# Gate's exponential kept in its PSUM bank, the keys' bias loaded with the first columns, and half 1's norms ahead of the maxima's subtraction

## The chip, the cores and the metric

The kernel runs on the 8 cores of one Trainium2 chip. Each core works on one of the 8 sequences alone, with the same program. The time is the device time of the slowest core in microseconds (us). Each core has TensorE (matmuls, results in PSUM), VectorE, ScalarE, GpSimd (no access to PSUM here) and the sync engine, whose queue issues every transfer of this kernel. The engines run their own instruction lists in order and meet only in semaphores.

## What is computed

A decoder layer of three blocks, each on the layer norm of x and each added to x: a time mixing block (RWKV) whose weighted averages run over time, cross attention with a small MLP behind it, and a linear layer on values quantized to 8 bits. Cut to what matters here:

```python
K, V, R = (mix(x, tm) @ W.T for tm, W in ((tmk, Wk), (tmv, Wv), (tmr, Wr)))
# scan over time, per channel, with a running maximum pp for stability
p = maximum(pp, U + k);  e1 = exp(pp - p);  e2 = exp(U + k - p)
y = (e1 * aa + e2 * v) / (e1 * bb + e2)
x = x + (sigmoid(R) * y) @ Wo.T
q = layernorm(x) @ Wq + bq;  k = ctx @ xWk + bk;  v = ctx @ xWv + bv   # 16 heads of 32
out = softmax(q k^T / sqrt(32)) v
x = x + relu(out @ W1 + b1) @ W2 + b2
x = x + dequantized(quantized(layernorm(x)) @ weight_q) + bias
```

Per core x is 512 tokens by 512 channels in fp32, the context 77 tokens by 384.

## The kernel before

The 512 tokens are two halves h of 256, each of two groups of 128 tokens (SUB = 2, so groups g = 0 to 3; LAST = 3). In the time mixing block channels lie on partitions: 4 chunks d of 128 channels. A unit n (0 to 7) is one chunk of one half, n = 4h + d. `project(n)` makes K, V and R of a unit by 4 fp32 matmuls each, which the trace shows as 8 records each (24 a unit). They go to the four banks of `bank_s`: K and V of a unit to bank q = n % 2, R to bank 2 + q.

For a unit, VectorE runs `maxima` (a scan, line 583), `key_gaps` (589), `recurrence` (two scans, 603 and 606, and the denominator `den`, 611) and `quotient`. The quotient multiplies `den` by 1 + exp(-R), line 618 ("the gate" below), and takes the reciprocal, line 621. The exponential comes from ScalarE (`gate`, line 907), which writes it to `er` in SBUF. GpSimd forms differences and the numerator (1111 to 1137), and `rw`, numerator times reciprocal; for unit 7 VectorE does the last (627). `rw` is split in a high and a low part (`rw_hi`, ScalarE 919; `rw_lo`, VectorE 632) for `output(h)`, the product with Wo (327 to 329), which first does chunks 0 to 2 and then chunk 3.

`maxima(n + 1)` and `key_gaps(n + 1)` stand ahead of `recurrence(n)` on VectorE. After unit 7's last result come the attention's first steps and half 1's norms: `highest` (667, 671: maxima of the scores and the offset for the exponentials), `add_mixed` (642), `statistics` (551, 553, 542), the deviation by GpSimd (1086), `normalize` (558), `shift` (680: the scores of heads 8 to 15 less their maximum, into `prob`), `split_x` (652). ScalarE takes the exponentials of heads 0 to 7 from the bank (958) and then those of heads 8 to 15 from `prob` (962), for which it waits for `shift`. In its list this stands ahead of two rounds of W1's rows (912), and these ahead of `split_x(1)` (937), the copy of the transposed tokens:

```python
            exponentials(0, 0)
            act.wait_ge(wo_full, NS)
            round_weights(w1_raw, w1_hi, w1_loaded, W1_ORDER[2:], w1_hi_ready)
            split_x(1)
            exponentials(0, 1)
            bias_q(1)
            attention(0)
```

GpSimd makes the low parts of W1 (1161) in two pairs of two, four instructions a pair. `queries` (355 to 357) needs the split transposed tokens, `scores(h, s)` (374 to 376) all four banks of `bank_s`, and `attend` (387, 396) the probabilities. There is no scheduler: every list is in the order that is written.

Of the kernel before, what the change touches and what calls it, by code (L numbers as in the profile page):

```python
# [27 lines left out]
NC = C // P  # L28
# [49 lines left out]
def decoder(nc, a):  # L78
    with ExitStack() as ctx:
# [3 lines left out]
        def sem(name):  # L83
# [46 lines left out]
        (w2_hi, qscale, qbias), (k, v, er, eb, e2, sums, num, den) = overlay(  # L130
            nc, ctx, [("w2_hi", [P, NF, C], F32R), ("qscale", [P, C], F32), ("qbias", [P, C], F32)],
            [("k", unit, F32), ("v", unit, F32), ("er", unit, F32), ("eb", unit, F32),
# [93 lines left out]
        def _(sp):  # L226
            for g in range(SUB):
                sp.dma_start(x[:, g], a["x"][g * P:(g + 1) * P, :]).then_inc(x_loaded[g], 16)
            for dst, src in ((decay_log, "W"), (bonus, "U"), (tm, "tm")):
                sp.dma_start(dst[:], a[src]).then_inc(small_loaded, 16)  # L230
            sp.dma_start(ctxT[:], chunks(a["ctxT"])).then_inc(ctx_loaded, 16)
            sp.dma_start(wk[:], chunks(a["xWk"])).then_inc(ctx_loaded, 16)
            sp.dma_start(bk[:], a["bk"]).then_inc(ctx_loaded, 16)
# [34 lines left out]
        def _(pe):  # L268
# [17 lines left out]
            def project(n, which=(K, V, R)):  # L286
                h, d = n // NC, n % NC
                for m in which:
                    need(pe, copied[V if m == K else m], n - 1)
                    if h == 0:  # L290
                        pe.wait_ge(mix_loaded[m][d], 16)
                    for c in range(NC):
                        if d == 0:
                            pe.wait_ge(xm_ready[m], NC * h + c + 1)
                        last = nc.tensor.matmul(bank_unit(m, n % 2), w_mix[:, m, c, d * P:(d + 1) * P],  # L295
                                                xm[:, h, m, c, :], start=(c == 0), stop=(c == NC - 1))
                    last.then_inc(full[m], 1)

            def context_keys():
                pe.wait_ge(ctx_loaded, 48)  # L300
                for d in range(NC):
                    for c in range(ND):
                        last = nc.tensor.matmul(bank_r[1][:, d * M:(d + 1) * M], wk[:, c, d * P:(d + 1) * P], ctxT[:, c, :],  # L303
                                                start=(c == 0), stop=(c == ND - 1))
                last.then_inc(key_full, 1)
# [28 lines left out]
            def transposes(h):  # L334
                pe.wait_ge(xn_ready, NS + SUB * h + SUB)
                if h:
                    pe.wait_ge(aa_ready, UNITS)
# [22 lines left out]
            def scores(h, s):  # L360
                if s == 0:
                    pe.wait_ge(q_lo_ready, NC * h + NC)
                if (h, s) == (0, 0):
                    pe.wait_ge(keys_lo_ready, HC)
                    for m in (K, V, R):
                        pe.wait_ge(copied[m], UNITS)
# [144 lines left out]
            scores(0, 1)  # L511
            transposes(1)
            context_values(range(ND - 1, ND))
            queries(1)
# [24 lines left out]
        def _(dve):  # L539
# [72 lines left out]

            def quotient(n):
# [4 lines left out]
                nc.vector.scalar_tensor_tensor(out=den[:], in0=er[:, q], scalar=1.0, in1=den[:], op0=ALU.add, op1=ALU.mult  # L618
                                               ).then_inc(gated_ready, 1)
                dve.wait_ge(gated_ready, n + 1)  # L620
                nc.vector.reciprocal(den[:], den[:]).then_inc(inv_ready, 1)  # L621

            def last_result():

                dve.wait_ge(inv_ready, UNITS)
                dve.wait_ge(num_ready, UNITS)
                nc.vector.tensor_tensor(rw[:, HALVES - 1, NC - 1, :], num[:], den[:], ALU.mult).then_inc(rw_ready, 1)
# [189 lines left out]
            add_mixed(SUB)  # L817
            shift(0, 0)
            statistics(1, SUB)
            add_mixed(LAST)  # L820
            statistics(1, LAST)
            for g in range(SUB, NS):
                normalize(1, g)
            highest(0, 1)
            split_x(1)
# [40 lines left out]
        def _(act):  # L866
# [36 lines left out]
            def gate(n):  # L903
                q = n % 2
                act.wait_ge(full[R], n + 1)
                need(act, gated_ready, n - 1)
                nc.scalar.activation(er[:, q], bank_unit(R, q), ACT.Exp, scale=-1.0).then_inc(copied[R], 1)
# [13 lines left out]
            def copy_keys():  # L921
                act.wait_ge(key_full, 1)
                act.wait_ge(ctx_loaded, 48)
# [103 lines left out]
            act.wait_ge(small_loaded, 48)  # L1027
# [53 lines left out]
        def _(pool):  # L1081
# [137 lines left out]
            for g in range(SUB, NS):  # L1219
                deviations(1, g)  # L1220
            split_hidden_weights(range(2, 4))
# [66 lines left out]
```

## Time and profile before

| | us |
|---|---|
| median of 3 runs (lowest, highest) | 185.23 (184.82, 186.09) |
| the profiled execution | 185.51 |
| its span, slowest core (core 2) | 183.3 |
| spans of cores 0 to 7 | 179.2, 183.0, 183.3, 181.2, 180.6, 177.2, 176.7, 181.0 |
| busy on core 2: TensorE, VectorE, ScalarE, GpSimd | 161.8, 131.9, 93.0, 105.8 |

The span runs from the first to the last instruction of a core; some 2.2 us of the execution lie outside. Busy time says which engine has most to do; what an edit is worth is read from who waits for whom in the stretch that it touches. The profile's times below are of core 2, if no other is named.

### The profile page before, as it was taken

How to read it: one execution, taken by the hardware profiler on the slowest of the kernel's cores; microseconds unless marked ns; L12 is line 12 of the kernel's file. 1: busy time of each engine (PE TensorE's matmuls, PEld its weight loads, DVE VectorE, ACT ScalarE, POOL GpSimd, SP SyncE). 2: the span in 40 equal slices, each digit the busy share in tenths (PEclk: the TensorE clock that was granted, in tenths of full speed). 3: DMA queues.
4: the chain of work that ended last, by engine and by line, in shares of the span. 5: the costliest groups of instructions: out<-in, count | busy, mean ns of one | idle time of the engine just before them, and what ended most of it. 6: DMA issues, size and time to landing. Idle time of an engine off the chain costs nothing.

```text
span 183.3 us, 2797 instructions; the slowest of 8 cores (176.7 to 183.3 us)
## 1 busy us (share of the span) xinstructions
PE 161.8 (88%) x960; PEld 136.0 (74%) x960; DVE 131.9 (72%) x235; ACT 93.0 (51%) x242; POOL 105.8 (58%) x121
## 2 busy tenths in 40 slices
PE   6859999999946998898884999999999999999960
PEld 6659889888825687787542975999887589989550
DVE  2580189999999789999889985964666374009894
ACT  7243256297266108265194757969632748511510
POOL 1270677889367898486829996050831155323491
PEclk9999999999995799999999999999999999999998
DMA  4899989995000000002930020000000000000005
GB/s 118 173 300 262 260 206 274 222 290 223 4 0 0 0 0 0 0 0 76 383 116 0 0 63 2 0 4 0 0 0 0 4 0 0 4 0 0 0 19 210
DMA packets 13436, 14.71 MB, mean 80 GB/s; under 512 B 1776, under 2 KB 8688, under 8 KB 13424
## 3 DMA queue, kind: packets, MB, share of 16 engines
q1 hardware_dynamic: 13424, 14.56, 27.8%
q8 instruction: 7, 0.11, 0.3%
q14 instruction: 5, 0.04, 0.1%
HBM read 13.51 MB, written 1.05 MB: 79 GB/s over the span
## 4 chain that ended last, share of the span: by engine, by line
PE 47%; DVE 33%; issue 8%; DMA 4%; ACT 3%; SPq 2%; POOL 1%; DVEq 0%; POOLq 0%; ACTq 0%
PE bank_s L295 8%; PE bank_m L422 4%; DVE den L621 4%; PE bank_m L423 4%; PE bank_m L424 4%; DMA bk<-in_bk 4%; PE bank_r L462 4%; PE bank_r L461 4%; PE bank_r L460 4%; DVE den L618 3%; PE bank_r L303 3%; DVE sums L603 3%; DVE pp L583 3%; PE bank_s L396 2%; PE bank_s L387 2%
## 5 line engine op out<-in xcount | busy, mean ns | idle before, releaser
L295 PE MATMUL bank_s<-xm,w_mix 128*128 128x256 f32 x192 | 44.6, 393 | 0.0
L295 PEld LDWEIGHTS bank_s<-xm,w_mix 128*128 128x128 f32 x192 | 37.9, 199 | 5.4
L1175 POOL TENSOR_TENSOR h_lo<-ht,h_hi 128x512 fp32r<-128x512 f32 x8 | 10.6, 1329 | 18.5 <-ACT h_hi L999 18.3
L1086 POOL TENSOR_TENSOR rstd<-vareps,neghalf 128x1 f32<-128x1 f32 x12 | 8.0, 664 | 19.4 <-DVE vareps L542 19.4
L422 PE MATMUL bank_m<-oT_hi,w_hi 128*128 128x256 f32 x64 | 18.3, 285 | 0.0
L424 PE MATMUL bank_m<-oT_hi,w_lo 128*128 128x256 f32 x64 | 17.9, 280 | 0.0
L423 PE MATMUL bank_m<-oT_lo,w_hi 128*128 128x256 f32 x64 | 17.9, 280 | 0.0
L886 ACT ACTIVATE k<-bank_s 128x256 f32<-128x256 f32 x8 | 3.1, 384 | 29.0 <-DVE eb L589 29.0
L621 DVE RECIPROCAL den<-den 128x256 f32<-128x256 f32 x8 | 14.0, 1753 | 0.3
L958 ACT ACTIVATE prob<-bank_s,offset 128x77 f32<-128x77 f32 x32 | 9.9, 337 | 6.5 <-DVE offset L671 6.5
L422 PEld LDWEIGHTS bank_m<-oT_hi,w_hi 128*128 128x128 f32 x64 | 12.1, 189 | 0.8 <-issue 0.8
L423 PEld LDWEIGHTS bank_m<-oT_lo,w_hi 128*128 128x128 f32 x64 | 12.0, 188 | 0.0
L327 PE MATMUL bank_r<-wo_hi,rw_hi 128*128 128x512 f32 x16 | 7.7, 483 | 4.8 <-DVE rw_lo L632 4.8
L424 PEld LDWEIGHTS bank_m<-oT_hi,w_lo 128*128 128x128 f32 x64 | 12.0, 187 | 0.0
L462 PE MATMUL bank_r<-w_lo,h_hi 128*128 128x512 f32 (+1 forms) x32 | 11.7, 366 | 0.0
L461 PE MATMUL bank_r<-w_hi,h_lo 128*128 128x512 f32 (+1 forms) x32 | 11.7, 365 | 0.0
L460 PE MATMUL bank_r<-w_hi,h_hi 128*128 128x512 f32 (+1 forms) x32 | 11.7, 365 | 0.0
L709 DVE TENSOR_TENSOR x<-x,bank_r 128x512 f32<-128x512 f32 x3 | 2.1, 685 | 13.0 <-PE bank_r L462 13.0
L971 ACT ACTIVATE probT<-bank_s 77x512 f32<-77x512 f32 x12 | 6.7, 589 | 9.1 <-PE bank_s L387 9.1
L1161 POOL TENSOR_TENSOR w_lo<-w_raw,w_hi 128x512 fp32r<-128x512 f32 x8 | 10.5, 1346 | 0.0
L551 DVE BATCH_NORM_STATS2 stats<-x 128x6 f32<-128x512 f32 x11 | 7.6, 691 | 3.0 <-DMA x<-in_x 2.8
L583 DVE TENSOR_TENSOR_SCAN pp<-decay,bank_s 128x256 f32<-128x256 f32 x4 | 2.7, 684 | 9.7 <-PE bank_s L295 9.7
(173 smaller groups left out, 472.0 us busy)
## 6 DMA issues: line engine op xcount, KB each, us to landing
w_raw<-in_xW SPq DMA_DIRECT2D x2, 2048.0 KB, 15.8
x<-in_x SPq DMA_DIRECT2D x4, 256.0 KB, 4.7
w_mix<-in_WkT SPq DMA_DIRECT2D x4, 256.0 KB, 6.5
w_mix<-in_WvT SPq DMA_DIRECT2D x4, 256.0 KB, 6.8
w_mix<-in_WrT SPq DMA_DIRECT2D x4, 256.0 KB, 6.2
wo<-in_WoT SPq DMA_DIRECT2D x1, 1024.0 KB, 9.0
wq_raw<-in_xWq SPq DMA_DIRECT2D x1, 1024.0 KB, 11.9
wk<-in_xWk SPq DMA_DIRECT2D x1, 768.0 KB, 6.5
```

The source lines that it names most:

```text
L295: last = nc.tensor.matmul(bank_unit(m, n % 2), w_mix[:, m, c, d * P:(d + 1) * P], xm[:, h, m, c, :], start=(c == 0), stop=(c == NC - 1))
L422: nc.tensor.matmul(out, w1_hi[:, c, cols], oT_hi[:, c, :], start=(c == 0), stop=False)
L423: nc.tensor.matmul(out, w1_hi[:, c, cols], oT_lo[:, c, :], start=False, stop=False)
L424: last = nc.tensor.matmul(out, w1_lo[:, c, cols], oT_hi[:, c, :], start=False, stop=(c == NC - 1))
L460: nc.tensor.matmul(bank[:, cols], h_hi[:, e, r], w2_hi[:, e, cols], start=(e == 0), stop=False)
L461: nc.tensor.matmul(bank[:, cols], h_lo[:, e, r], w2_hi[:, e, cols], start=False, stop=False)
L462: last = nc.tensor.matmul(bank[:, cols], h_hi[:, e, r], w2_lo[:, e, cols], start=False, stop=(e == NF - 1))
L583: nc.vector.tensor_tensor_scan(pp[:, d, 1 + h * TT:1 + (h + 1) * TT], decay[:, d:d + 1].to_broadcast([P, TT]), bank_unit(K, q), first, ALU ...
L621: nc.vector.reciprocal(den[:], den[:]).then_inc(inv_ready, 1)
L958: last = nc.scalar.activation(prob[:, s, head], bank_s[:, c, col:col + M], ACT.Exp, scale=SCALE, bias=offset[:, s, head:head + 1], accum_o ...
L1161: nc.gpsimd.tensor_tensor(w1_lo[:, i, cols], w1_raw[:, i, cols], w1_hi[:, i, cols].bitcast(F32), ALU.subtract).then_inc(w1_ready, 1)
L1175: nc.gpsimd.tensor_tensor(h_lo[:, 2 * i:2 * i + 2, :], ht[:, i % H_SLOTS], h_hi[:, 2 * i:2 * i + 2, :].bitcast(F32), ALU.subtract).then_in ...
```

## The change

The gate's exponential is written back into R's own PSUM columns; VectorE's line 618 reads it from there. R's bank is then free only once the gate has run, so `project(n)`'s R waits for the gate of unit n - 2, and `scores(0, 0)` for the gate of unit 7. Unit 7's reciprocal goes to the PSUM bank of its decay, and the last product reads it there. The keys' bias bk is loaded ahead of ctxT and wk and counted with the small columns, so that `context_keys` waits for ctxT and wk alone. On VectorE half 1's additions, statistics and norms come ahead of `shift(0, 0)`, and `split_x(1)` ahead of `highest(0, 1)`. On TensorE `transposes(1)` and the last of `context_values` come ahead of `scores(0, 1)`. GpSimd waits for half 1's norms ahead of W1's second pair. ScalarE's list keeps its order. The diff, with its places in words:

```diff
@@ buffers: er is gone
-        (w2_hi, qscale, qbias), (k, v, er, eb, e2, sums, num, den) = overlay(
+        (w2_hi, qscale, qbias), (k, v, eb, e2, sums, num, den) = overlay(
@@ sync queue
-            for dst, src in ((decay_log, "W"), (bonus, "U"), (tm, "tm")):
+            for dst, src in ((decay_log, "W"), (bonus, "U"), (tm, "tm"), (bk, "bk")):
                 sp.dma_start(dst[:], a[src]).then_inc(small_loaded, 16)
             sp.dma_start(ctxT[:], chunks(a["ctxT"])).then_inc(ctx_loaded, 16)
             sp.dma_start(wk[:], chunks(a["xWk"])).then_inc(ctx_loaded, 16)
-            sp.dma_start(bk[:], a["bk"]).then_inc(ctx_loaded, 16)
@@ tensor: project, context_keys, transposes, scores
-                    need(pe, copied[V if m == K else m], n - 1)
+                    need(pe, gated_ready if m == R else copied[V], n - 1)
-                pe.wait_ge(ctx_loaded, 48)
+                pe.wait_ge(ctx_loaded, 32)
                 if h:
-                    pe.wait_ge(aa_ready, UNITS)
+                    pe.wait_ge(rw_ready, UNITS)
                     pe.wait_ge(keys_lo_ready, HC)
-                    for m in (K, V, R):
-                        pe.wait_ge(copied[m], UNITS)
+                    pe.wait_ge(copied[V], UNITS)
+                    pe.wait_ge(gated_ready, UNITS)
@@ tensor: the order
             output(1)
             context_values(range(ND - 1))
-            scores(0, 1)
             transposes(1)
             context_values(range(ND - 1, ND))
+            scores(0, 1)
             queries(1)
@@ vector: quotient, last_result
+            def inverse(n):
+                return bank_decay(n % 2) if n == UNITS - 1 else den[:]
-                nc.vector.scalar_tensor_tensor(out=den[:], in0=er[:, q], scalar=1.0, in1=den[:], op0=ALU.add, op1=ALU.mult
+                nc.vector.scalar_tensor_tensor(out=den[:], in0=bank_unit(R, q), scalar=1.0, in1=den[:], op0=ALU.add, op1=ALU.mult
-                nc.vector.reciprocal(den[:], den[:]).then_inc(inv_ready, 1)
+                nc.vector.reciprocal(inverse(n), den[:]).then_inc(inv_ready, 1)
-                nc.vector.tensor_tensor(rw[:, HALVES - 1, NC - 1, :], num[:], den[:], ALU.mult).then_inc(rw_ready, 1)
+                nc.vector.tensor_tensor(rw[:, HALVES - 1, NC - 1, :], num[:], inverse(UNITS - 1), ALU.mult
+                                        ).then_inc(rw_ready, 1)
@@ vector: the order
             highest(0, 0)
-            add_mixed(SUB)
-            shift(0, 0)
-            statistics(1, SUB)
-            add_mixed(LAST)
-            statistics(1, LAST)
+            for g in range(SUB, NS):
+                add_mixed(g)
+                statistics(1, g)
             for g in range(SUB, NS):
                 normalize(1, g)
+            shift(0, 0)
+            split_x(1)
             highest(0, 1)
-            split_x(1)
             shift(0, 1)
@@ scalar: gate, copy_keys, start
-                need(act, gated_ready, n - 1)
-                nc.scalar.activation(er[:, q], bank_unit(R, q), ACT.Exp, scale=-1.0).then_inc(copied[R], 1)
+                nc.scalar.activation(bank_unit(R, q), bank_unit(R, q), ACT.Exp, scale=-1.0).then_inc(copied[R], 1)
-                act.wait_ge(ctx_loaded, 48)
-            act.wait_ge(small_loaded, 48)
+            act.wait_ge(small_loaded, 64)
@@ gpsimd
             for g in range(SUB, NS):
                 deviations(1, g)
+            pool.wait_ge(xn_ready, 2 * NS)
             split_hidden_weights(range(2, 4))
```

TensorE between the queries of half 0 and the first scores, before:

```order
L355 MATMUL bank_r1<-xT_hi,wq_hi 128x256 [waits xT_lo_ready]
L356 MATMUL bank_r1<-xT_lo,wq_hi 128x256
L357 MATMUL bank_r1<-xT_hi,wq_lo 128x256
L295 MATMUL bank_s<-xm,w_mix 128x256 [waits r_copied]
L295 MATMUL bank_s<-xm,w_mix 128x256 x3
L374 MATMUL bank_s<-keys_hi,q_hi 128x308 [waits v_copied,k_copied,r_copied,keys_lo_ready,q_lo_ready]
L375 MATMUL bank_s<-keys_hi,q_lo 128x308
```

and changed:

```order
L354 MATMUL bank_r1<-xT_hi,wq_hi 128x256 [waits xT_lo_ready]
L355 MATMUL bank_r1<-xT_lo,wq_hi 128x256
L356 MATMUL bank_r1<-xT_hi,wq_lo 128x256
L294 MATMUL bank_s<-xm,w_mix 128x256 [waits gated_ready]
L294 MATMUL bank_s<-xm,w_mix 128x256 x3
L373 MATMUL bank_s<-keys_hi,q_hi 128x308 [waits v_copied,gated_ready,keys_lo_ready,q_lo_ready]
L374 MATMUL bank_s<-keys_hi,q_lo 128x308
```

No instruction moved; R and the first scores now wait for the gate (gated_ready), not for ScalarE's exponential (r_copied).

TensorE, the end of `scores(0, 1)`, `transposes(1)` (out of xn), the last part of `context_values` (wv) and the first query of half 1, before:

```order
L374 MATMUL bank_s<-keys_hi,q_hi 128x308
L375 MATMUL bank_s<-keys_hi,q_lo 128x308
L376 MATMUL bank_s<-keys_lo,q_hi 128x308
L342 MATMUL bank_m0<-ident,xn 128x128 [waits aa_ready,xn_ready]
L342 MATMUL bank_m0<-ident,xn 128x128 x3
L342 MATMUL bank_m1<-ident,xn 128x128 x4
L312 MATMUL bank_r0<-wv,ctxT 77x512
L355 MATMUL bank_m0<-xT_hi,wq_hi 128x256 [waits xT_lo_ready]
```

and changed, from the first parts of `context_values` on:

```order
L311 MATMUL bank_r0<-wv,ctxT 77x512 [waits x1_ready,wv_loaded]
L311 MATMUL bank_r0<-wv,ctxT 77x512
L341 MATMUL bank_m0<-ident,xn 128x128 [waits rw_ready,xn_ready]
L341 MATMUL bank_m0<-ident,xn 128x128 x3
L341 MATMUL bank_m1<-ident,xn 128x128 x4
L311 MATMUL bank_r0<-wv,ctxT 77x512
L373 MATMUL bank_s<-keys_hi,q_hi 128x308 [waits first_exp_ready,s_read]
L374 MATMUL bank_s<-keys_hi,q_lo 128x308
```

The twelve matmuls of the scores went from ahead of the transposes to behind them.

VectorE from the first `highest` on (smax, offset), before:

```order
L671 TENSOR_SCALAR offset<-smax 128x16 [waits smax_ready]
L642 TENSOR_TENSOR x<-x,bank_r0 128x512 [waits wo_full]
L680 TENSOR_TENSOR prob<-bank_s,smax 128x308 [waits smax_ready]
L680 TENSOR_TENSOR prob<-bank_s,smax 128x308
L551 BN_STATS stats<-x 128x6 [waits x1_ready]
L553 BN_AGGR mv<-stats 128x2 [waits stats_ready]
L542 TENSOR_SCALAR vareps<-mv 128x1 [waits mv_ready]
L642 TENSOR_TENSOR x<-x,bank_r1 128x512 [waits wo_full]
L551 BN_STATS stats<-x 128x6 [waits x1_ready]
L553 BN_AGGR mv<-stats 128x2 [waits stats_ready]
L542 TENSOR_SCALAR vareps<-mv 128x1 [waits mv_ready]
L558 TENSOR_SCALAR xn<-x,mv,rstd 128x512 [waits rstd_ready] x2
```

and changed, from the second addition on:

```order
L645 TENSOR_TENSOR x<-x,bank_r1 128x512 [waits wo_full]
L550 BN_STATS stats<-x 128x6 [waits x1_ready]
L552 BN_AGGR mv<-stats 128x2 [waits stats_ready]
L541 TENSOR_SCALAR vareps<-mv 128x1 [waits mv_ready]
L557 TENSOR_SCALAR xn<-x,mv,rstd 128x512 [waits rstd_ready] x2
L683 TENSOR_TENSOR prob<-bank_s,smax 128x308 [waits smax_ready]
L683 TENSOR_TENSOR prob<-bank_s,smax 128x308
L655 TENSOR_TENSOR xT_lo<-bank_m0,xT_hi 128x512 [waits xT_hi_ready]
L655 TENSOR_TENSOR xT_lo<-bank_m1,xT_hi 128x512 [waits xT_hi_ready]
L670 TENSOR_REDUCE smax<-bank_s 128x16 [waits s_full]
```

The subtraction of the maxima (prob out of bank_s) went behind both norms, and the split of the tokens ahead of the second maxima.

## Rows read from the trace of the kernel before

**Rows 1.** The chain that ended last: start us, us, what.
```profile
3.54 0.49 SPq L232
4.07 7.16 DMA bk<-in_bk
11.28 5.40 PE bank_r L303 x24
```

**Rows 2.** The page, part 6: DMA issues, KB each, us to landing.
```profile
wk<-in_xWk SPq DMA_DIRECT2D x1, 768.0 KB, 6.5
```

**Rows 3.** Timeline, TensorE's projections: start us, us, count last.
```profile
16.48 4.13 PE L295 MATMUL bank_s<-xm,w_mix 128*128 128x256 f32 x9
30.67 20.24 PE L295 MATMUL bank_s<-xm,w_mix 128*128 128x256 f32 x93
```

**Rows 4.** Two VectorE lines: ns min/median/max, first and last start.
```profile
L618 DVE SCALAR_TENSOR_TENSOR den<-er,den x8: 418/838/849, 30.3 to 84.6; 128x256 f32<-128x256 f32 x8
L658 DVE SCALAR_TENSOR_TENSOR q_lo<-bank_r,bq,q_hi x4: 472/474/474, 81.1 to 82.2; 128x256 fp32r<-128x256 f32 x4
```

**Rows 5.** Timeline, GpSimd and VectorE, units 0 and 1.
```profile
31.59 2.04 POOL L1095 TENSOR_TENSOR dx<-xnT 128x512 f32<-128x512 f32 x2
36.83 0.92 POOL L1128 TENSOR_TENSOR num<-e,v 128x256 f32<-128x256 f32 x1
37.19 0.84 DVE L618 SCALAR_TENSOR_TENSOR den<-er,den 128x256 f32<-128x256 f32 x1
```

**Rows 6.** Timeline, VectorE and TensorE, units 3 to 5.
```profile
53.47 0.83 DVE L618 SCALAR_TENSOR_TENSOR den<-er,den 128x256 f32<-128x256 f32 x1
56.42 0.80 PE L327 MATMUL bank_r<-wo_hi,rw_hi 128*128 128x512 f32 x1 [4.04 <-DVE rw_lo L632]
62.09 0.50 PE L327 MATMUL bank_r<-wo_hi,rw_hi 128*128 128x512 f32 x1 [0.18 <-DVE rw_lo L632]
```

**Rows 7.** Timeline, TensorE, from R of unit 7 to output(1).
```profile
80.68 1.89 PE L295 MATMUL bank_s<-xm,w_mix 128*128 128x256 f32 x8
83.13 0.38 PE L374 MATMUL bank_s<-keys_hi,q_hi 128*128 128x308 f32 x1 [0.57 <-ACT er L907]
84.89 0.40 PE L327 MATMUL bank_r<-wo_hi,rw_hi 128*128 128x512 f32 x1
89.85 0.50 PE L327 MATMUL bank_r<-wo_hi,rw_hi 128*128 128x512 f32 x1 [0.60 <-DVE rw_lo L632]
```

**Rows 8.** Timeline, VectorE, norms of half 1 to the probabilities.
```profile
91.27 0.68 DVE L642 TENSOR_TENSOR x<-x,bank_r 128x512 f32<-128x512 f32 x1
95.37 0.54 DVE L558 TENSOR_SCALAR xn<-x,mv,rstd 128x512 f32<-128x512 f32 x1
96.36 1.48 DVE L558 TENSOR_SCALAR xn<-x,mv,rstd 128x512 f32<-128x512 f32 x1 [0.44 <-POOL rstd L1086]
97.75 1.43 DVE L667 TENSOR_REDUCE smax<-bank_s 128x16 f32<-128x1232 f32 x1
99.22 1.00 DVE L671 TENSOR_SCALAR offset<-smax 128x16 f32<-128x16 f32 x1
105.03 0.80 DVE L696 TENSOR_TENSOR prob<-prob,sinv 128x616 f32<-128x616 f32 x1
```

**Rows 9.** Timeline, ScalarE, the same stretch.
```profile
93.81 0.76 ACT L962 ACTIVATE prob<-prob 128x616 f32<-128x616 f32 x1
94.42 2.04 ACT L912 ACTIVATE w_hi<-w_raw 128x1024 fp32r<-128x1024 f32 x2
98.64 1.08 ACT L937 ACTIVATE xT_hi<-bank_m 128x512 fp32r<-128x512 f32 x2 [2.19 <-PE bank_m L342]
```

**Rows 10.** Timeline, half 1's first query and attend(0)'s first copies.
```profile
100.87 0.38 PE L355 MATMUL bank_m<-xT_hi,wq_hi 128*128 128x256 f32 x1 [1.02 <-DVE xT_lo L652]
107.56 1.07 ACT L971 ACTIVATE probT<-bank_s 77x512 f32<-77x512 f32 x2
```

**Rows 11.** TensorE on core 4: stretch, its us, busy (x), granted clock.
```profile
95.20:98.50 3.30, 3.30 (x12) 0.50 0.00 0
```

More of the change, by code:

```diff
@@ L129, in decoder @@
         unit = [P, 2, TT]
-        (w2_hi, qscale, qbias), (k, v, er, eb, e2, sums, num, den) = overlay(
+        (w2_hi, qscale, qbias), (k, v, eb, e2, sums, num, den) = overlay(
             nc, ctx, [("w2_hi", [P, NF, C], F32R), ("qscale", [P, C], F32), ("qbias", [P, C], F32)],
-            [("k", unit, F32), ("v", unit, F32), ("er", unit, F32), ("eb", unit, F32),
+            [("k", unit, F32), ("v", unit, F32), ("eb", unit, F32),
              ("e2", unit, F32), ("sums", [P, NC, 2, T + 1], F32),
```

## Prediction

> **What bounds the kernel now.** I read the chain that ended last first, in order of time, then the timeline of each engine where the chain changes hands, then who waited for whom. Four stretches matter. To 27.6 us TensorE is late: it starts `context_keys` at 11.28, when bk lands [rows 1], and then has no gap until unit 1. From there to 62 the chain runs on VectorE, unit by unit, while TensorE is ahead of it and stands still for 4.04 us, until 56.42 [rows 6]. From 62 to 114 VectorE, TensorE and ScalarE hand over to each other some ten times; the edits of order lie here. From 114 on the chain is TensorE's matmuls and nothing is edited. So the change is worth what it takes off the chain ahead of 114.
>
> **The start.** bk is the last of three loads that `context_keys` waits for. wk is issued at 3.54 and lands 6.5 later, at 10.04 [rows 1, 2]. In the changed kernel wk is issued one slot later (4.07 less 3.54, 0.53), so it lands between 10.04 and 10.57: TensorE starts 0.7 to 1.2 earlier. I take 0.9, the middle. ScalarE's first exponential now waits for bk too, which costs nothing: its user, VectorE, is busy with the norms a microsecond longer. What of the 0.9 arrives is less sure. On this core the first 9 records of unit 0 take 4.13 us, 0.46 each, where later ones take 20.24 / 93 = 0.218 [rows 3]: TensorE ran at the lower of its two levels there. If it rises at the same moment as before, of 0.9 us won at half rate 0.45 is left; if the earlier matmuls bring the rise forward past these nine, 9 x 0.24 = 2.2 come on top. I take 0.9.
>
> **The gate.** Line 618 takes 838 ns in the median of 8 and 418 at the least [rows 4]. In unit 1 it starts at 37.19, inside a GpSimd instruction (36.83 to 37.75), and ends 0.28 behind that one's end [rows 5]: it waited for it. The nearest row for its new form, one operand in PSUM and one in SBUF, is line 658 with 474 ns for the same 256 columns [rows 4]. So 0.84 becomes 0.47, 0.37 less, in the seven units in which it waits. The Trainium skill (SBUF — State Buffer, Who interferes with whom) says that a VectorE instruction with two SBUF inputs and a GpSimd one that reads SBUF exclude each other for a whole instruction, and that one with a single SBUF input does not; by this the 0.84 is 0.42 and a wait, and the trace agrees. The skill (VectorE: DVE Perf Modes, The TRN2 errata) also has a rule that speaks against the edit, 120 fixed cycles from PSUM against 58 from SBUF, an estimated 0.06 us dearer; the rows differ by 0.05, and by 0.42 instead of 0.37 the five units below would give 2.1.
> Where does the 0.37 arrive? Unit 0: no, since behind it the mix waits for GpSimd's dx, which ends at 33.63 [rows 5] whatever VectorE does. Units 1 to 4: yes, VectorE has no idle time there, and `rw_lo` of unit 3, for which TensorE waits at 62.09 [rows 6], comes 4 x 0.37 earlier. Unit 5: yes, it stands ahead of the token split that starts the queries. Unit 6: no, since the split of q behind it waits for the queries that end at 80.7 [rows 7]. Unit 7: it takes 0.42 already. So 5 x 0.37 = 1.85; bounds 0 (the gate stays at 0.84) and 7 x 0.37 = 2.6.
>
> **R waits for the gate.** A projection is 8 records, 8 x 0.218 = 1.74, and a unit 5.2. The run of 93 ends at 50.9 [rows 3], so R of unit 5 started at 49.2. It now waits for unit 3's gate, which ended at 54.30 [rows 6]: 54.30 - 0.9 - 3 x 0.37 = 52.3. Queued behind it stand the matmuls of `output(0)`: 1.74 for R, then 18 at 0.23, to 58.2. They are wanted when rw_lo of unit 3 comes, 62.05 - 0.9 - 1.48 = 59.7. So the wait is covered by the 4.04 of idle time with 1.5 to spare. At the lower level (the first record after the idle stretch took 0.80 against 0.50 for its like at 62.09 [rows 6]) everything takes twice as long, 5.9 more at worst, 4.4 behind the cover; for part of the stretch it stays under the cover. I take 0 and keep +2.
>
> **The first scores wait for the last gate.** `scores(0, 0)` started at 83.13, as the exponential was ready; it now waits for the gate of unit 7, which started at 84.6 and took 0.42 [rows 4], so 85.0, and in the new form 85.05. That is 1.95 later in the frame of before. Queued behind are 12 matmuls (83.13 to 84.89), then 18 of `output(1)`, 4.2 us, which ended at 89.1 and stood until 89.85 for rw_lo [rows 7]. Now they end at 85.05 + 1.76 + 4.2 = 91.0. The tail comes 1.15 later, and rw_lo, which the quicker last product brings forward, is no longer waited for: that part of the edit earns nothing.
>
> **The norms.** In the frame of before: the tail of `output(1)` starts at 91.0, and its first sum is there 0.9 on, 91.9, where the addition began at 91.27 [rows 8]. From there to the end of the second norm, 97.84, it was 6.6. Of these the subtraction of the maxima, in their midst, took 0.8 (two instructions at 0.4), and the second norm 1.48 against 0.54 for its neighbour [rows 8], beside GpSimd's W1 work, which now stands back: 0.9. So 91.9 + 6.6 - 0.8 - 0.9 = 96.8 against 97.84: 1.0 won.
>
> **What is late next is ScalarE.** Its list is not reordered. The exponential of heads 8 to 15 at 93.81 waits for `shift(0, 0)`, which now ends at 96.8 + 0.8 = 97.6. Behind it on the same engine stand two rounds of W1, 2.04, and the token copy, which before ran at 98.64 with 2.19 of idle time ahead of it [rows 9]. Now the exponential goes at 97.65, W1 0.6 behind it at 98.25 and the copy 1.9 behind that at 100.15, 1.5 later than before. Before, VectorE stood 1.0 between the copy's first half (99.2) and its split, with the maxima and the offset (97.75 to 100.22 [rows 8]), which now come behind it. That leaves the queries 0.5 late, at 101.4 instead of 100.87 [rows 10]: the 1.0 won has become 0.5 lost. `highest(0, 1)` then starts at 101.9 instead of 97.75; 1.4 on comes the offset, which may wait for GpSimd's W1 work, now moved here, as it did at 99.22: 1.00 [rows 8]. Offset done at 103.5 to 104.5, before 100.2. From it to the probabilities of line 696 it was 105.83 - 100.22 = 5.6 [rows 8], of which 0.5 was VectorE's other work; then transposes, 0.45. So the copy that opens `attend(0)`, before at 107.6 [rows 10], comes at 109.1 to 110.1: 1.5 to 2.5 late, I take 2.0. After it the attention and everything behind move as one block.
>
> **The sum**, against the profiled execution (185.51, which lies 0.3 above the median of 185.23): 185.5 - 0.9 - 1.85 + 2.0 = 184.8. A measurement of this kernel can tell about 1% from no change, that is 183.4 and 187.1.
>
> **Rivals.**
> *The clock falls in the new idle stretches (slower).* TensorE gets idle stretches of some 2.5 us (82.5, by the row at 83.13, to 85.05, ahead of the scores [rows 7]), 2.3 ahead of the transposes and 1.5 to 2.5 ahead of `attend(0)`. Core 4, after 1.9 us of idle time ahead of its transposes, worked at a granted clock of 0.50, the lower level (1.2 GHz), from 95.2 to 98.5 [rows 11]. After the first one the path is TensorE's (12 + 18 matmuls, 6 us); the lower level through 3.3 of them, as core 4 had it, does half the work and costs 1.7. One fall leaves 186.5, two 188. Against it: on core 2 the stretch of 1.9 us brought no fall. It decides from one fall on the slowest core on top of a start that gives nothing back.
> *ScalarE is not in the way (faster).* If `shift(0, 0)` or the W1 rounds turn out shorter or hidden, the norms keep their 1.0 and the second maxima's delay is absorbed: 185.5 - 0.9 - 1.85 - 0.7 = 182.1. The order of ScalarE's list speaks against it.
> *The rise comes earlier (faster).* The start gives 0.9 + 2.2 on the cores that are slowest now: 182.6, or 183 with another core the slowest.
> *The gate stays at 0.84.* Then 185.5 - 0.9 + 2.0 = 186.6.
>
> **How the numbers follow.** Forecast 184.8, own range 183.5 to 186.5: 0.45. Clock rival 0.23 (186.5 to 188.3). ScalarE not in the way 0.12. Earlier rise 0.15. Gate as before 0.05. Faster by over 1%: 0.12 + most of 0.15 = 0.25. Slower by over 1%: most of the clock rival, 0.20. Within: 0.55. Range 182.4 to 187.6, which leaves out the far ends of the two fast cases and of the slow one.
>
> **What would show it.** Right: `context_keys` starts near 10.4; the new line 620 takes 0.47 in all units; R of unit 5 waits, with no wait of VectorE behind it; the first scores wait 2.5 us for VectorE; ScalarE idles 4 us ahead of line 962 and copies the tokens right behind W1's rounds. Wrong: the time from the last gate to `attend(0)` grows by less than 1 or over 3 us; VectorE waits for TensorE in units 4 to 6; or granted clocks near 90 us differ from those of before.

## The result, and the profile after

| | before | changed |
|---|---|---|
| median us (lowest, highest), 4 runs each | 185.14 (184.82, 186.09) | 192.57 (191.41, 194.63) |
| ratio, 95% interval | | 1.036 (1.031 to 1.041) |
| span of the slowest core | 183.3 (core 2) | 190.6 (core 0) |

The change makes the kernel 3.6% slower, 6.7 us; the forecast was 184.8 in a range of 182.4 to 187.6. Ratios use only executions in which no die ran longer than the other at a lower granted clock (two of the changed kernel's four, 191.41 and 192.53), and for e13 and e14 below, which had too few, single cores are compared. For the two slowest cores the loss splits without a rest: the start 11.28 to 11.14 (-0.1), from there to the end of the last gate 73.7 to 72.0 (-1.7), on to the first sum of output(1) 6.3 to 9.7 (+3.4), on to the first matmul of hidden(0) 22.9 to 28.6 (+5.8), and from there to the end 69.2 to 69.1. So the gate's gain came nearly as forecast, the start's did not, and the stretch from the last gate to hidden(0), the first matmul behind the attention, was priced at +2.0 and cost 9.2 here.

The chain that ended last, changed kernel, core 0, in order of time (start, us, what). Its rows answer to [rows 7 to 10].

```profile
82.82 0.34 DVE den L620
83.30 0.60 PE bank_s L373
...
86.71 0.43 PE bank_r L326
...
92.84 0.70 DVE x L645
...
97.29 0.55 DVE xn L557
97.84 0.78 DVE prob L683 x2
98.78 0.48 issue
99.26 2.00 ACT w_hi L913 x2
101.26 0.48 ACT xT_hi L937
101.77 1.29 DVE xT_lo L655 x2
103.06 1.36 DVE smax L670
104.44 3.29 DVE offset L674
107.75 1.00 ACT prob L958 x6
...
112.07 0.81 DVE prob L699
112.93 1.83 PE bank_s L386 x8
...
121.53 0.32 PE bank_m L421
```

Read from the top: the gate, the first scores behind it, `output(1)`, the sum, the second norm, and then the queue that the prediction drew: subtraction, W1 rounds, token copy, token split, second maxima. Two things were not in it. The offset, a row of 16 columns, stands there for 3.29 us. And the matmuls behind each wait of TensorE are slow. The clock in three stretches (columns: busy time and count of each engine, then the granted clock):

```profile
core 0: us, PE busy (x) PEld busy (x) DVE busy (x) ACT busy (x) POOL busy (x), PEclk, DMA share, GB/s
83.20:86.50 3.30, 3.21 (x12) 3.24 (x13) 2.78 (x3) 0.42 (x1) 3.30 (x4) 0.50 0.84 249
...
89.20:93.40 4.20, 4.20 (x19) 3.14 (x17) 0.56 (x1) 1.79 (x12) 0.00 (x0) 1.00 0.90 240
...
113.00:116.50 3.50, 3.50 (x20) 2.44 (x20) 2.32 (x7) 1.78 (x3) 3.50 (x4) 0.52 0.27 77
```

At 0.50, the lower level of 1.2 GHz, a record of the first scores comes every 0.26 us, and every 0.14 at 1.00. TensorE had waited ahead of each (engine, line, what it waited for: us in all, times, longest):

```profile
PE bank_s L386 <- DVE prob L699: 4.5, 1, 4.5
PE bank_s L294 <- DVE den L620: 3.6, 2, 2.8
PE bank_s L373 <- DVE den L620: 3.0, 1, 3.0
PE bank_m L341 <- DVE xn L557: 2.3, 1, 2.3
```

Before, TensorE waited 0.57 us ahead of the first scores [rows 7] and 1.85 ahead of the transposes of half 1, and not at all ahead of an R or of `attend(0)`, which it reached straight from the queries. GpSimd in the same part (start, us, engine, line, what, idle time ahead and who ended it):

```profile
96.47 0.79 POOL L1086 TENSOR_TENSOR rstd<-vareps,neghalf 128x1 f32<-128x1 f32 x1 [1.18 <-DVE vareps L541]
100.45 5.03 POOL L1161 TENSOR_TENSOR w_lo<-w_raw,w_hi 128x512 fp32r<-128x512 f32 x4 [3.19 <-ACT w_hi L913]
105.42 1.81 POOL L1223 MEMSET probT<- 128x2048 f32 x1
107.16 0.53 POOL L1225 MEMSET vals<- 128x512 f32 x1
```

The offset begins inside the last of the four splits and ends at 107.72, 0.03 behind the last memset (107.69). It does so on all 8 cores, after 3.00 to 3.28 us. GpSimd's own wait for the norms, the one in the diff, did not come last here: it is ScalarE's W1 rounds that it waits for (3.19), and those stand behind the late subtraction.

The gate itself does what was wanted (line 620, min, median, max in ns), against [rows 4], and wk lands 7.1 us behind its issue (4.0 to 11.1), against 6.5 [rows 2]:

```profile
L620 DVE SCALAR_TENSOR_TENSOR den<-bank_s,den x8: 410/425/425, 30.2 to 82.7; 128x256 f32<-128x256 f32 x8
```

### The profile page after: what moved, and what is told of

Read it like the earlier page. It is cut to its first block, busy times and chain, and to the rows that moved or that the text cites. A ratio compares the mean times of both kernels' runs of the same rounds, so it can differ in the third digit from the quotient of the medians.

```text
span 190.6 us, 2791 instructions; the slowest of 8 cores (187.2 to 190.6 us)
## 1 busy us (share of the span) xinstructions
PE 162.3 (85%) x960; PEld 137.3 (72%) x960; DVE 128.1 (67%) x235; ACT 93.2 (49%) x242; POOL 104.7 (55%) x121
## 4 chain that ended last, share of the span: by engine, by line
PE 52%; DVE 27%; issue 7%; ACT 6%; DMA 4%; SPq 2%; POOL 1%; DVEq 0%; ACTq 0%; POOLq 0%
PE bank_s L294 8%; PE bank_m L421 4%; PE bank_m L422 4%; PE bank_m L423 4%; DMA wk<-in_xWk 4%; PE bank_r L461 3%; PE bank_r L460 3%; PE bank_r L459 3%; PE bank_s L386 3%; PE bank_r L302 3%; DVE den L623 2%; PE bank_s L395 2%; DVE sums L602 2%; DVE pp L582 2%; DVE offset L674 2%
## 5 line engine op out<-in xcount | busy, mean ns | idle before, releaser
L294 PE MATMUL bank_s<-xm,w_mix 128*128 128x256 f32 x192 | 45.1, 395 | 3.6 <-DVE den L620 3.6
L1086 POOL TENSOR_TENSOR rstd<-vareps,neghalf 128x1 f32<-128x1 f32 x12 | 8.0, 666 | 22.9 <-DVE vareps L541 22.9
L421 PEld LDWEIGHTS bank_m<-oT_hi,w_hi 128*128 128x128 f32 x64 | 12.1, 189 | 0.9 <-issue 0.8
L623 DVE RECIPROCAL den<-den 128x256 f32<-128x256 f32 x7 | 12.3, 1753 | 0.2
L971 ACT ACTIVATE probT<-bank_s 77x512 f32<-77x512 f32 x12 | 6.8, 589 | 11.1 <-PE bank_s L386 11.1
L386 PE MATMUL bank_s<-ident,prob 128*77 128x128 f32 x48 | 7.3, 300 | 4.5 <-DVE prob L699 4.5
L386 PEld LDWEIGHTS bank_s<-ident,prob 128*77 128x77 f32 x48 | 5.9, 160 | 6.9 <-DVE prob L699 4.7
L1166 POOL TENSOR_TENSOR prob<-prob,sinv 128x616 f32<-128x616 f32 x4 | 6.7, 1675 | 5.9 <-DVE sinv L693 5.9
```

Of the source, the lines that this page charges most:

```text
L386: last = nc.tensor.transpose(bank_pt[i % len(bank_pt)][0:M, j * TT + s * P:j * TT + (s + 1) * P], prob[:, s, 2 * i + j, :], ident[:])
L421: nc.tensor.matmul(out, w1_hi[:, c, cols], oT_hi[:, c, :], start=(c == 0), stop=False)
L623: nc.vector.reciprocal(inverse(n), den[:]).then_inc(inv_ready, 1)
```

## The experiments

The start of `context_keys` differs by up to 2.4 us between cores of one kernel, and the first gate, counted from it, by 5, with TensorE's clock there. So the comparisons below rest, beside the ratios, on two stretches that each core repeats to within 0.1 us unless TensorE's clock falls or GpSimd holds a VectorE instruction for another time (the last gate on two cores of e3, 1.52 us instead of 0.42): G, from the end of the last gate to the start of the first sum, and H, from there to the first matmul of hidden(0). The table has medians of 8 cores (in a profiled execution), and in H the part up to the end of the second offset, from there to the first copy of `attend(0)`, and from that to hidden(0).

| kernel | ratio (interval) | G | H | to offset | to copy | to hidden |
|---|---|---|---|---|---|---|
| before | 1 | 6.28 | 22.88 | 8.95 | 7.35 | 6.58 |
| forecast for the change | 0.998 | 6.9 | 24.3 | 12.1 | 5.6 | 6.6 |
| changed | 1.036 (1.031-1.041) | 8.56 | 29.20 | 14.9 | 6.37 | 8.03 |
| e1 order alone | 1.037 (1.035-1.039) | 6.29 | 29.21 | 14.9 | 6.38 | 7.97 |
| e2 gate alone | 1.006 (1.002-1.010) | 8.56 | 22.87 | 8.95 | 7.33 | 6.58 |
| e3 start alone | 0.998 (0.995-1.001) | 6.29 | 23.06 | 8.95 | 7.52 | 6.58 |
| e4 memsets moved | 1.012 (1.009-1.016) | 8.55 | 25.09 | 12.6 | 5.91 | 6.59 |
| e5 idle filled | 1.018 (1.011-1.024) | 6.95 | 27.37 | 14.9 | 5.91 | 6.59 |
| e9 both | 1.006 (1.003-1.009) | 6.95 | 25.09 | 12.6 | 5.91 | 6.59 |

(The forecast's numbers are its own: gate done at 85.0 in its frame, sum 91.9, offset 104.0, copy 109.6.)

**One part at a time.** e1 is the kernel before with the three edits of order, e2 with the gate's, e3 with the start's; their diffs are the pieces of the one above.

> The kernel before with the three edits of order alone (transposes of half 1 ahead of the second scores, norms of half 1 ahead of the maxima's subtraction and the token split ahead of the second maxima, GpSimd's wait for the norms); gate and start as before. In the changed kernel the stretch from the first sum of output(1) to the first matmul of hidden(0) grew from 22.9 us (91.27 to 114.21) to 28.7 (92.84 to 121.53). Theory A (the order makes most of the loss, by ScalarE's late exponential and by the offset's wait for GpSimd): this stretch grows by about 5.8 here too, and the time is 185.1 + 5.8 = 190.9. Theory B (the loss comes from the late first scores and the lower clock behind them, which the order only passes on): 186 to 187.5, as the prediction had it for this stage (+2.0 at most, less the 1.15 of the late tail).

> The kernel before with the gate's exponential kept in its PSUM bank, the waits of TensorE that go with it and the last product's new operand; order and start as before. Theory A: five gates of 0.42 us are won (2.1), and the first sum of output(1) comes 1.6 us later than before all the same (92.84 against 91.27), so +1.6 in all: about 186.5. Theory B: the wait ahead of the first scores brings the lower clock at the scores and again further on: 188 or more, with granted clocks near 90 and near 110 us as low as in the changed kernel. Third case, the prediction's own terms (2.1 won, first scores hidden except 1.15): 184.2.

> The kernel before with keys' bias loaded with the first columns, nothing else. By the prediction's term 0.9 us faster, 184.2, with context_keys starting 0.7 to 1.2 us earlier on each core. Rival: in the changed kernel the cores started it at 9.9 to 11.3 us, before at 9.6 to 11.8, so the loads land when they land and nothing is won: 185.0 to 185.3.

Measured: the order alone costs the whole 3.7%; G is untouched, H grows by 6.3. Theory A holds, and by more than it said. The gate alone costs 0.6%, about theory A's 186.5: its gain and the 2.3 us that G grows by nearly cancel. The lower clock came at the first scores on all 8 cores, as theory B has it, but on seven of them not again behind, and the time is far from its 188: as the cause of most of the loss theory B is out. The start gives nothing that can be told from zero: in e3 `context_keys` starts at 10.2 to 11.8 us, median 11.4, before 9.6 to 11.8, median 11.0. The reason is wk, which lands 6.1 to 7.8 us behind its issue in e3 and 5.3 to 6.8 before. The 0.9 of the forecast was not there.

**The offset's wait.** GpSimd's two memsets go ahead of its second pair of W1 splits:

```diff
             pool.wait_ge(xn_ready, 2 * NS)
-            split_hidden_weights(range(2, 4))
             nc.gpsimd.memset(probT[:], 0.0).then_inc(pt_zeroed, 1)
             pool.wait_ge(aa_ready, UNITS)
             nc.gpsimd.memset(vals[:], 0.0).then_inc(vals_zeroed, 1)
+            split_hidden_weights(range(2, 4))
```

> The changed kernel with GpSimd's two memsets (probT, vals, 1.81 and 0.53 us) ahead of its second pair of W1 splits instead of behind it; there GpSimd stood idle for 3.19 us. In the changed kernel the offset (line 674) took 3.28 us and ended when the last memset did, on every core. If it is held by GpSimd's instructions in a row, it now waits for one W1 split at most, ends up to 2.3 us earlier, and the time falls from 192.6 to about 190.5. If it only happens to end there, or other work on ScalarE comes last anyway: 192.3 to 192.8.

Measured: the ratio falls from 1.036 to 1.012, 4.4 us, twice the expected. Kernel e4, core 0, VectorE and GpSimd:

```profile
103.13 0.73 DVE L674 TENSOR_SCALAR offset<-smax 128x16 f32<-128x16 f32 x1
...
96.33 1.80 POOL L1222 MEMSET probT<- 128x2048 f32 x1 [0.64 <-DVE xn L557]
98.07 0.53 POOL L1224 MEMSET vals<- 128x512 f32 x1
98.82 5.02 POOL L1161 TENSOR_TENSOR w_lo<-w_raw,w_hi 128x512 fp32r<-128x512 f32 x4 [0.22 <-ACT w_hi L913]
```

The memsets now fill idle time, the splits are not later, and the offset ends with the last split: 2.3 us. Another 1.9 are in the table's last two columns: with a shorter wait ahead of `attend(0)` no core's clock falls there (6.59 instead of 8.03, 5.91 instead of 6.37). The offset's wait had brought the other loss with it.

**The clock.** Transposes of the identity, of which nobody reads the result, in TensorE's idle stretches of the changed kernel; 18 here, 16 ahead of the norms, 28 ahead of `attend(0)`:

```diff
                     pe.wait_ge(copied[V], UNITS)
+                    fill(bank_r[0], 18)
                     pe.wait_ge(gated_ready, UNITS)
```

> The changed kernel with transposes of the identity put into TensorE's three new idle stretches, into banks nobody reads: 18 ahead of the wait for the last gate, 16 ahead of the norms of half 1, 28 ahead of attend(0). If the lower clock behind these stretches comes from their idleness, the granted clock stays at 1 there; from the last gate to the first sum of output(1) it takes 7.0 us as on the one core without a fall (8.4 to 9.7 on the others), from the queries to hidden(0) up to 1.7 less, and the time falls from 192.6 to 189 to 190.5. If the fall has another cause, or the transposes only take the place of the wait, 192 to 193.5.

> The changed kernel with the memsets moved and TensorE's idle stretches filled (18, 16 and 10 transposes of the identity). If the offset's wait and the lower clock are two separate causes: from the last gate to the first sum 6.95 us as in the filled kernel, from there to hidden(0) 25.1 less the 0.5 that the lower clock cost at the second scores, 24.6, and the time 188.3 - 1.6 - 0.5 = 186.2. If one was the other's cause: 188 to 188.5, or 189 and more.

Measured: e5 takes 189.2, and in the profiled execution no core's clock falls between 56 and 180 us. Kernel e5, core 0:

```profile
82.00:88.70 6.70, 6.70 (x34) 5.74 (x35) 4.47 (x5) 2.06 (x12) 4.61 (x4) 1.00 0.87 254
88.70:93.90 5.20, 4.46 (x25) 2.62 (x23) 4.44 (x11) 0.92 (x6) 1.34 (x2) 1.00 0.35 84
```

So without the idle time there is no lower clock; G is 6.95, as the forecast had it without a fall. The length of one wait does not decide alone, though. The same 3.02 us ahead of the first scores stand in eight of these kernels, and the clock fell there on 7 of 8 cores of the changed kernel, on 8 in e2, on 5 in e8 and on 2 in e10. In e10 it fell on all 8 behind a wait of 1.98 ahead of `attend(0)`, in e4 on none behind 1.8 to 2.2. What decides is open. With both remedies (e9) the time is 186.2, the number expected, though not quite in its parts: H is 25.1 and not 24.6, as the offset ends with the last split either way (it waited 0.99 here and 0.73 in e4). The two remedies add up but for an overlap. By the ratios they explain 5.6 of 6.7 us (1.036 to 1.006); alone they are worth 4.4 and 3.4, and the 2.2 of overlap are, to 0.3, the 1.9 of the fall in `attend(0)`, which either one prevents.

**Is ScalarE what is late?** From the kernel with the memsets moved (25.09), e7 puts the subtraction back where it was, e8 puts ScalarE's token copy ahead of its W1 rounds:

```diff
@@ e8, ScalarE
             act.wait_ge(wo_full, NS)
-            round_weights(w1_raw, w1_hi, w1_loaded, W1_ORDER[2:], w1_hi_ready)
             split_x(1)
+            round_weights(w1_raw, w1_hi, w1_loaded, W1_ORDER[2:], w1_hi_ready)
```

> The changed kernel with the memsets moved (188.3) and the subtraction of the maxima back between the first sum and its statistics; the maxima of scores 1 stay behind the token split. The prediction's ScalarE theory: the exponential, the two W1 rounds and the token copy wait for this subtraction, so the copy comes about 1.5 us earlier and with it the queries and the second maxima; less 0.8 that the norms lose: 25.1 us from the first sum to hidden(0) become 23.5 to 24, time 186.8 to 187.3. Rival: what is left of the loss (25.1 against 22.9) is that the second maxima and scores stand behind the transposes, and ScalarE is not in the way: 188 to 189.

> The changed kernel with the memsets moved (188.3) and ScalarE's copy of the tokens ahead of its second pair of W1 rounds. The ScalarE theory: the copy no longer stands behind two rounds of 1.0 us, queries(1) starts 1.9 us earlier after the norms and the second maxima too; 25.1 us from the first sum to hidden(0) become 23.2 to 24.0, time 186.4 to 187.2; GpSimd's W1 splits start later and may hold the offset for one more split of 1.3. Rival (not in the way): 188 to 189.

Measured: H 25.48 for e7 and 24.82 for e8, ratios 1.019 (1.013 to 1.025) and 1.015 (1.009 to 1.021). By these medians the theory fails, but the clock stood in between. On all 8 cores of e7 and six of e8 the clock was at 0.50 in the stretch of the transposes and the second scores, which then end so late that the token copy is not what is waited for. On the two cores of e8 whose clock was up there, the queries start 3.47 us behind the transposes instead of 4.62, the second maxima 8.7 us behind the first sum instead of 10.1, and the offset is done at 11.1 instead of 12.6. Kernel e8, core 0 (clock up) and core 2 (clock at 0.50 from 95.2), VectorE; the first sum is at 93.52 and 89.08:

```profile
102.24 1.44 DVE L670 TENSOR_REDUCE smax<-bank_s 128x16 f32<-128x1232 f32 x1 [0.40 <-PE bank_s L375]
103.72 0.90 DVE L674 TENSOR_SCALAR offset<-smax 128x16 f32<-128x16 f32 x1
...
99.45 1.44 DVE L670 TENSOR_REDUCE smax<-bank_s 128x16 f32<-128x1232 f32 x1 [2.03 <-PE bank_s L375]
```

On those two cores another fall, in `attend(0)`, took 1.2 back; without it their H would be 23.6, inside the 23.2 to 24.0 that the theory expected. So with the clock up ScalarE's token copy is in the way of the second maxima, as the prediction had it, and is worth 1.5 us there. Late second scores, which stand behind norms and transposes, hide it where the clock is down.

**Which edit of order, then?** e10 is e7 with the second scores ahead of the transposes again on TensorE, e13 is e10 with the maxima ahead of the token split again on VectorE:

```diff
@@ e13, VectorE (left of e10: this swap and GpSimd's wait)
-            split_x(1)
             highest(0, 1)
+            split_x(1)
```

> The changed kernel with the memsets moved, the subtraction of the maxima back, and on TensorE the second scores ahead of the transposes again; of the order edits only VectorE's token split ahead of the second maxima and GpSimd's wait for the norms stay. If the rest of the loss (25.1 and 25.5 us from the first sum to hidden(0), against 22.9) is that the second scores stand behind the norms and transposes and so on the way to attend(0): 22.9 to 23.5 and 186.0 to 186.5. If it is the later second maxima on VectorE or GpSimd's later W1 splits: 25, and 188.3.

> The kernel of the scores put back first, and the second maxima ahead of the token split on VectorE again: of the order edits only GpSimd's wait for the norms is left, with the gate in its bank, the start and the moved memsets. If the swap is what is left of the loss: from the first sum to hidden(0) 22.1 (22.9 less the 0.7 that the wait gave), no idle time of 2 us ahead of attend(0) and no lower clock there, and the time 1 to 2 us below 188.6, about that of the gate-only kernel (ratio 1.006) less 0.7: 185.5 to 186.5. If it is not: 24.3 as there.

Measured: e10 24.26, of which 1.2 is a fall of the clock in `attend(0)` (6.24 for 5.91 to the copy, 7.51 for 6.58 to hidden), so 23.0 without, within the 22.9 to 23.5 expected; ratio 1.018 (1.012 to 1.024), whose slowest core also met a long fall at the first scores. e13 has H 21.1 to 21.5 on cores 2 to 7 (cores 0 and 1 are left out, as their granted clock was 0.81 or less from 19 us to 180). The swap is worth 2.7, of which 1.2 is the fall that it prevents. TensorE's waits, kernel e13, core 2:

```profile
PE bank_m L341 <- DVE xn L557: 1.3, 1, 1.3
PE bank_m L354 <- DVE xT_lo L655: 0.4, 1, 0.4
PE bank_s L386 <- DVE prob L699: 0.2, 1, 0.2
```

The 4.5 ahead of L386 have become 0.2. And 21.5 is 1.4 less than before: GpSimd's wait for the norms and the moved memsets are good edits, which the two swaps, of the second scores and of the second maxima, had buried.

**Why did the offset wait so long?** e14 is the changed kernel with only the large memset moved.

> The changed kernel with only the large memset (probT, 1.81 us) ahead of the second pair of W1 splits, the small one (vals, 0.53 us) still behind them. The offset starts inside the last split as in the changed kernel. If VectorE is let in between two splits but not between a split and a memset: it ends with the small memset, at 1.4 to 1.6 us. If it was the length or the number of what came behind: it ends with the last split, at 0.7 to 1.0 us. The time is close to that of both memsets moved in either case: ratio 1.012 to 1.02.

Kernel e14, core 0, VectorE and GpSimd:

```profile
103.46 1.46 DVE L674 TENSOR_SCALAR offset<-smax 128x16 f32<-128x16 f32 x1
...
99.41 5.02 POOL L1161 TENSOR_TENSOR w_lo<-w_raw,w_hi 128x512 fp32r<-128x512 f32 x4 [0.69 <-ACT w_hi L913]
104.36 0.53 POOL L1225 MEMSET vals<- 128x512 f32 x1
```

It ends at 104.92, with the memset (104.89) and not with the split (104.42), on all 8 cores, at 1.16 to 1.46. H is 25.5 on the two cores whose clock stays up and 26.8 on the four where it falls in `attend(0)`, so the one memset behind the splits costs 0.5 at least against e4's 25.1. Between two splits the offset is let in: e10's ends at 100.84 with two more splits to come. A memset ahead does not keep it out if a split comes next: in e15 below it ends with the small memset on all 8 cores (0.97), and four splits follow. But on three cores of e13 it was let in between the two memsets (0.51), so "held while a memset is next" is what these kernels mostly do, and not a law.

**A better kernel.** The gate-only kernel lost in G what it won, because the first scores wait for VectorE. e6 copies the last gate's exponential to SBUF as before and keeps the other seven in PSUM; e11 copies it to the PSUM bank of the decay of unit 6, free by then; e12 adds GpSimd's wait to e11, and e15 the moved memsets. All four load the keys' bias first, as the change does; TensorE's and VectorE's order is that of before.

```diff
+        def gate_exp(n):
+            return bank_decay(n % 2 ^ 1) if n == UNITS - 1 else bank_unit(R, n % 2)
...
-                    pe.wait_ge(gated_ready, UNITS)
+                    pe.wait_ge(copied[R], UNITS)
+                    pe.wait_ge(gated_ready, UNITS - 1)
```

> Gate in PSUM for units 0 to 6 alone, the last gate's exponential copied to SBUF as before, so that the first scores wait for ScalarE's copy and not for VectorE's gate; keys' bias with the first columns; order of before. By what the gate-only kernel showed (about 2.1 us won up to the last gate, 2.1 lost from there to the first sum: 8.4 against 6.3), the gain should now stay: 185.1 - 2.1 = 183.0. If the wait of R for the gate two units back costs as much as it wins, or a lower clock comes elsewhere: 184.5 to 185.5.

> The kernel with the last gate's exponential copied to SBUF (183.9), but copied to a free PSUM bank (that of the decay of unit 6) instead. There the last gate took 1.52 us beside GpSimd's W1 splits and the first sum came 8.7 us after the first scores, the tail of output(1) waiting for VectorE; with the gate at 0.42 it should come 6.9 to 7.6 after them: 182.1 to 182.8. Rival: the first maxima, ahead of the first sum on VectorE, then set it, and nothing or little is won: 183.5 to 184.

> The kernel of the other bank with GpSimd's wait for the norms of half 1 ahead of its second pair of W1 splits. The second norm takes 1.48 us where the first takes 0.54; if it is held by that W1 split, the wait gives 0.93 us: 0.9 below the kernel without it, 181.2 to 181.9. Rival: the offset of scores 1 and GpSimd's probabilities come later by as much and are next on the way: the same time as without.

> The kernel of the other bank with GpSimd's wait for the norms and both memsets ahead of the second pair of W1 splits; order of TensorE and VectorE as before. If the two gains behind the first sum add up: 21.5 us from there to hidden(0) instead of 22.15, 11.9 from the last gate but one to it as there, and 0.6 less in all than its 181.9: 181.3, ratio 0.977 to 0.982 to the kernel before. If the held offset was off the way: no change, 22.15.

| kernel | us | ratio (interval) | first scores to sum | H |
|---|---|---|---|---|
| before | 185.1 to 185.7 | 1 | 8.14 | 22.88 |
| e6 last gate in SBUF | 183.9 | 0.990 (0.986-0.994) | 8.72 | 22.87 |
| e11 in another bank | 182.4 | 0.987 (0.982-0.992) | 7.31 | 22.87 |
| e12 and GpSimd waits | 181.8 | 0.982 (0.977-0.986) | 7.31 | 22.15 |
| e15 and memsets moved | 181.5 | 0.976 (0.972-0.980) | 7.32 | 21.52 |

e15 beats the kernel before by 2.4% and the changed one by 5.8%. e6 missed its 183.0, as the last gate, read from SBUF again, took 1.52 us beside GpSimd's splits; in e11 it took 0.41. From e11 to e12 the second norm tells the gain (core 0 of each):

```profile
92.20 1.48 DVE L562 TENSOR_SCALAR xn<-x,mv,rstd 128x512 f32<-128x512 f32 x1 [0.45 <-POOL rstd L1094]
```

```profile
92.79 0.55 DVE L562 TENSOR_SCALAR xn<-x,mv,rstd 128x512 f32<-128x512 f32 x1 [0.45 <-POOL rstd L1094]
```

That is 0.93, of which 0.72 reaches hidden(0). The ratios of e11 and e12 overlap; the stretches, repeated on every core, do not.

## Why the prediction was wrong

The time was wrong mostly by one term of the sum, the +2.0 from the last gate on. On the slowest core it measured 9.2 up to hidden(0): 2.7 for the lower clock behind the first scores, 2.3 for the offset held by GpSimd's memsets, 1.2 for the lower clock in `attend(0)`, and 2.9 for the queue itself (with both removed, in e9). The prediction's own signs of being wrong came: the time from the last gate to `attend(0)` grew by 7.2 in the median of the cores (limit 3), and the granted clock was 0.50 up to 89.2 us on core 0, where that of before's slowest core was 1.00.

1. **The start, -0.9: not there.** On the slowest cores 0.14, in e3 nothing. The step took it that wk would land as it had; it took 7.1 instead of 6.5 and 0.5 of later issue came on top.
2. **The gate, -1.85: the mechanism right, the size partly.** Line 620 takes 0.42 in all units, by which the text had 2.1. By the Trainium skill (SBUF — State Buffer, Who interferes with whom) a VectorE instruction with at most one SBUF input, outside its two-port modes, does not contend with GpSimd; here the trace agrees, 425 ns in the median against 838. From the first gate to the first queries every core of the kernels with the old gate (before, e1, e3) takes 44.6 us. With the new gate it is 42.5, 2.1 less = 5 x 0.42, where the clock did not fall near 52 us, and 43.1 where it did.
3. **R's wait: taken as 0.** TensorE stands 2.8 us ahead of unit 5's R, covered as forecast, but the clock falls behind it on 5 of 8 cores and costs these 0.6. Ahead of the last gate another 0.5 goes to the split of `rw_lo` (0.95 beside GpSimd, 0.42 before), a term that the prediction did not have. So of the 2.1 there are 1.7 left at the last gate on a core without the fall, such as the slowest, and 1.1 on the others; that 1.7 is near the 1.85 forecast is luck, as one term was too small and one was missing.
4. **The first scores' wait: right in its queue**, 6.9 from the last gate to the sum without a fall (e5: 6.95). The clock rival, priced at 1.7 a fall, adds 1.6 in the median and 2.7 on cores 0 and 6, whose clock stayed low up to 89 and 88 us.
5. **The norms: right.** The second took 0.55; from the sum to the transposes 6.62 became 5.05.
6. **ScalarE late, and the offset behind it: this is the step that failed**, "offset done at 103.5 to 104.5 ... I take 2.0". The queue was right up to the second maxima (forecast 10.0 us behind the sum, measured 10.1), and the queries' delay too (9.5 and 9.7). But the offset's wait was taken from the row of before, at most 1.00, although the work behind it on GpSimd, two memsets, now stood back to back with the splits; it was 3.28. With it TensorE's wait became 4.1 to 4.5, and the second fall came, another 1.9 in the median (0.5 up to the copy, 1.4 behind it). With memsets moved and idle stretches filled the stage costs 32.0 against 29.2, +2.9; the forecast had +2.0.
7. **The chances.** The clock rival had 0.23, with one or two falls; in the changed kernel all 8 cores had two or three from the first scores on, and five one near 52 us as well. What spoke against it was core 2 of before, which kept its clock after 1.9 us of waiting; three other cores of before, core 4 among them, did not. The new waits were 3.0 and 4.5 us long, and the nearest row to them was the 4.04 of [rows 6], around which the clock fell on all 8 cores. Even two falls, at the rival's price, gave 188.

What stays open: why wk lands later, and which idle time brings a fall. The rest of e9 is accounted for: the stage's +2.9 less the 1.7 that is left of the gates makes +1.2, and its ratio of 1.006 is 1.1 us.

## What to carry to other kernels

Ask of each new wait of TensorE how long it leaves it idle, and price the slow matmuls behind it as part of the wait: here filling the waits gave back 3.4 of 6.7 us, half of the loss. Before a step is moved, write down which of two chains the next stage waits for, as the saving must be in that one: the transposes came 1.6 us earlier behind the sum, and the second offset 5.9 later. And a short VectorE instruction beside a busy GpSimd is to be priced by what GpSimd has queued there, up to the whole row of it, and not by its own length.

## What the runs showed of the hardware

- A 16-column `tensor_scalar` of VectorE was held by GpSimd for up to 3.28 us. Wherever a split came next on GpSimd, it was let in at the end of the running instruction (77 cases in ten kernels: 1.00 before, 0.76 in e10, 1.22 in e12, 0.97 in e15). Wherever a memset came next it was held on (all cores of the changed kernel, e1, e5, e14 and e15, five of e13), except on three of the 8 cores of e13. The Trainium skill (SBUF — State Buffer, Who interferes with whom) says of VectorE's two-port modes, which a `tensor_scalar` can enter, that whoever issues first holds the shared ports for the whole instruction and the other is blocked. The runs agree, and show that over several GpSimd instructions in a row the wait can last to the end of the row.
- A granted clock of 0.50 followed waits of TensorE of 3.0 us at the first scores on 7 of 8 cores of the changed kernel and on all 8 of e2, but on 2 of 8 in e10, and on none where 18 transposes filled the wait. One such fall cost 1.6 us there (8.56 against 6.95 from the last gate to the sum).
